# Closing rows, gates and edge sums of a graph network: four stages rewritten as two, in run order

## What was changed

The preparation also counts the edges of each destination and keeps the reciprocals. The rows of tails and of nodes run in one stage, side by side: nodes go in double chunks, whose scaling and closing sum are done by GpSimd, and the closing sum of nodes goes straight to the output. Tails go from the last chunk to the first, and a scan along each partition's run of edges spreads the tail's normalised row to the edges that share it. GpSimd gathers the source rows of the first 14 chunks in that stage, and those of the other 14 in the gates. The gates normalise the gathered rows, read the destination's rows turned from memory, form the sigmoid by logarithm and exponential, sum the messages by a scan along each run, and scatter the sums.

```diff
@@ build
-        run(g, rows(g, "out_edges"))
-        run(g, rows(g, "out"))
-        run(g, gates(g))
-        run(g, aggregate(g, "edge"))
+        with nc.sbuf_tensor("RG", [P, RING * C, D + HEADS], F32) as RG:
+            g["RG"] = RG
+            run(g, tail_rows(g), node_rows(g))
+            run(g, gates(g))
@@ prepare: one more segmented sum, of ones, for the reciprocal counts RC
...
+            sc.total(v, Y, X)
+            v.tensor_scalar(Y[:], Y[:], 1.0, None, ALU.max)
+            v.drain()
+            v.reciprocal(g["RC"][:], Y[:, :, 0])
...
@@ two new functions
+RING = 14
+def node_rows(g):
...
+    def scaled(po, n):
+        k = n % 2
+        po.wait_ge(st["rb"], n + 1)
+        po.wait_ge(st["y"], max(n - 1, 0))
+        po.tensor_tensor(X[:, k].rearrange("p c (h e) -> p c h e", h=HEADS),
+                         R[:, k, :, 0:D].rearrange("p c (h e) -> p c h e", h=HEADS),
+                         over(rb[:, k].unsqueeze(3), [P, C2, HEADS, HC]), ALU.mult).then_inc(st["mu"], 1)
+    def stats(v, n):
+        k = n % 2
+        v.wait_ge(st["mu"], n + 1)
+        v.wait_ge(st["h"], max(n - 1, 0))
+        v.tensor_tensor(X[:, k], X[:, k], A[:, k], ALU.add)
+        v.drain()
+        norm_stats(v, st, X[:, k], small[:, k], S6)
...
+    def sum_y(po, n):
+        k = n % 2
+        po.wait_ge(st["h"], n + 1)
+        po.tensor_tensor(H[:, k], H[:, k], X[:, k], ALU.add).then_inc(st["y"], 1)
...
+    w.on("sync", (load, 0), (store, 4), after=end_sp)
+    w.on("vector", (stats, 2), (shares, 1), (shift, 2))
+    w.on("scalar", (root, 2), (apply, 2))
+    w.on("gpsimd", (sum_y, 3), (scaled, 1))
+def tail_rows(g):
...
+    def gather(po, n):
+        b = n % 4
+        if n >= RING:
+            return
+        if n >= 4:
+            po.wait_ge(got[b], base[f"g{b}"] + 16 * C * (n // 4))
+        for c in range(C):
+            po.indirect_dma_start(out=RG[:, n * C + c, :], out_offset=None, in_=d["res"],
+                                  in_offset=bass.IndirectOffsetOnAxis(ap=g["IDR"][:, R_SRCROW, n * C + c:n * C + c + 1], axis=0),
+                                  bounds_check=g["last_of"][RES], oob_is_err=False).then_inc(got[b], 16)
...
+    def stats(v, m):
+        k, b = m % 2, m % 3
+        v.wait_ge(ld[b], 32 * (m // 3 + 1))
+        v.wait_ge(st["ba"], max(m - 2, 0))
+        v.tensor_scalar(rb[:], R[:, b, :, D:WM], 1.0e-8, None, ALU.add)
+        v.drain()
+        v.reciprocal(rb[:], rb[:])
+        v.drain()
+        v.tensor_tensor(X[:, b].rearrange("p c (h e) -> p c h e", h=HEADS),
+                        R[:, b, :, 0:D].rearrange("p c (h e) -> p c h e", h=HEADS),
+                        over(rb[:].unsqueeze(3), [P, C, HEADS, HC]), ALU.mult)
+        v.drain()
+        v.tensor_tensor(X[:, b], X[:, b], A[:, b], ALU.add)
+        v.drain()
+        norm_stats(v, st, X[:, b], small[:, k], S6)
...
+    def tail_sum(po, m):
+        k, b = m % 2, m % 3
+        po.wait_ge(st["h"], m + 1)
+        po.wait_ge(sb_[k], 16 * (m // 2))
+        po.tensor_tensor(BA[:, k], X[:, b], HD[:, k].rearrange("p e c -> p c e"), ALU.add).then_inc(st["ba"], 1)
+    def spread(v, m):
+        n, k = chunk_of(m), m % 2
+        v.wait_ge(st["ba"], m + 1)
+        v.scalar_tensor_tensor(out=HD[:, k, :, C - 1], in0=SPR[:, 1 - k, :, 0], scalar=F["same_next"][:, n * C + C - 1:n * C + C],
+                               in1=HD[:, k, :, C - 1], op0=ALU.mult, op1=ALU.add)
+        v.drain()
+        v.wait_ge(st["tr"], max(2 * m - 2, 0))
+        v.tensor_tensor_scan(SPR[:, k].rearrange("p e c -> p (e c)")[:, ::-1], FN[:, k].rearrange("p e c -> p (e c)")[:, ::-1],
+                             HD[:, k].rearrange("p e c -> p (e c)")[:, ::-1], 0.0, ALU.mult, ALU.add).then_inc(st["sp"], 1)
...
+    w.on("sync", (load, 0), (store, 4), after=end_sp)
+    w.on("gpsimd", (tail_sum, 2), (gather, 0), before=begin_po, after=end_po)
+    w.on("vector", (stats, 1), (spread, 2), (shift, 1), before=begin_v)
+    w.on("scalar", (turned, 3), (root, 1), (apply, 1), before=begin_act)
+    w.on("tensor", (turn, 2))
 def gates(g):
...
+    def gather(po, n):
+        j = n + RING
+        if j >= ECH:
+            return
+        po.wait_ge(st["xs"], n + 1)
+        for c in range(C):
+            po.indirect_dma_start(out=RG[:, n * C + c, :], out_offset=None, in_=d["res"],
+                                  in_offset=bass.IndirectOffsetOnAxis(ap=IDR[:, R_SRCROW, j * C + c:j * C + c + 1], axis=0),
+                                  bounds_check=g["last_of"][RES], oob_is_err=False).then_inc(got[j % 4], 16)
...
+    def root(act, n):
+        k = n % 2
+        act.wait_ge(st["var"], n + 1)
+        act.activation(small[:, k, 3, :], small[:, k, 1, :], ACT.Ln, bias=g["eps_col"][:], scale=1.0 / D)
+        act.drain()
+    def inverse(act, n):
+        k = n % 2
+        act.activation(small[:, k, 2, :], small[:, k, 3, :], ACT.Exp, scale=-0.5).then_inc(st["root"], 1)
...
+    def logs(act, n):
+        k = n % 2
+        act.wait_ge(st["ab"], n + 1)
+        act.wait_ge(st["u"], max(n - 1, 0))
+        act.activation(LG[:, k], TT[:, k], ACT.Ln, bias=1.0).then_inc(st["lg"], 1)
+    def exponents(v, n):
+        k = n % 2
+        v.wait_ge(st["lg"], n + 1)
+        v.wait_ge(st["sg"], max(n - 1, 0))
+        v.scalar_tensor_tensor(out=SP[:, k], in0=ZB[:, k, :, D:2 * D], scalar=0.0, in1=LG[:, k, :, D:2 * D],
+                               op0=ALU.max, op1=ALU.add)
+        v.scalar_tensor_tensor(out=U[:, k], in0=ZB[:, k, :, 0:D], scalar=0.0, in1=LG[:, k, :, 0:D],
+                               op0=ALU.min, op1=ALU.subtract).then_inc(st["u"], 1)
+    def sigmoids(act, n):
+        k = n % 2
+        act.wait_ge(st["u"], n + 1)
+        act.wait_ge(st["ms"], max(n - 1, 0))
+        act.activation(SG[:, k], U[:, k], ACT.Exp).then_inc(st["sg"], 1)
...
+    def sums(v, n):
         k, i = n % 2, n // 2
+        v.wait_ge(st["sg"], n + 1)
+        v.tensor_tensor(MS[:, k].rearrange("p e c -> p c e"), SG[:, k], SP[:, k], ALU.mult).then_inc(st["ms"], 1)
+        v.drain()
+        v.scalar_tensor_tensor(out=MS[:, k, :, 0], in0=ACC[:, 1 - k, :, C - 1], scalar=F["same_prev"][:, n * C:n * C + 1],
+                               in1=MS[:, k, :, 0], op0=ALU.mult, op1=ALU.add)
+        v.drain()
+        v.wait_ge(st["fp"], n + 1)
+        v.tensor_tensor_scan(ACC[:, k].rearrange("p e c -> p (e c)"), FP[:, k].rearrange("p e c -> p (e c)"),
+                             MS[:, k].rearrange("p e c -> p (e c)"), 0.0, ALU.mult, ALU.add)
+        v.drain()
+        v.wait_ge(sca[k], base[f"sc{k}"] + 16 * C * i)
+        v.tensor_tensor(O[:, k], ACC[:, k].rearrange("p e c -> p c e"),
+                        over(g["RC"][:, n * C:(n + 1) * C].unsqueeze(2), [P, C, D]), ALU.mult).then_inc(st["nm"], 1)
+    def scatter(po, n):
+        k = n % 2
+        po.wait_ge(st["nm"], n + 1)
+        po.wait_ge(lb[n % 3], 16 * (n // 3 + 1))
+        po.tensor_tensor(O[:, k], O[:, k], BA[:, n % 3], ALU.add).then_inc(st["ob"], 1)
+        po.wait_ge(st["ob"], n + 1)
+        for c in range(C):
+            po.indirect_dma_start(out=out, in_=O[:, k, c, :], in_offset=None,
+                                  out_offset=bass.IndirectOffsetOnAxis(ap=IDR[:, R_OUT, n * C + c:n * C + c + 1], axis=0),
+                                  bounds_check=g["last_of"][NP], oob_is_err=False).then_inc(sca[k], 16)
...
-    w.on("sync", (store_base, 1), (load, 1), before=begin_sp, after=end_sp)
-    w.on("gpsimd", (fetch, 0))
-    w.on("tensor", (turn, 1), (multiply, 2), before=begin_pe)
-    w.on("scalar", (to_sbuf, 1), (exps, 2), (store, 3), after=end)
-    w.on("vector", (add_bias, 2), (messages, 3), before=begin_v)
+    w.on("sync", (load, 0), (load_h, 1), (load_base, 3), before=begin_sp)
+    w.on("gpsimd", (scatter, 4), (gather, 1), after=end_po)
+    w.on("tensor", (turn, 2), (multiply, 2), before=begin_pe, after=end_pe)
+    w.on("scalar", (turned, 2), (logs, 3), (root, 1), (inverse, 1), (sigmoids, 4), (flags, 4), (apply, 1), (exps, 2))
+    w.on("vector", (stats, 1), (exponents, 3), (shift, 1), (sums, 4), (add_bias, 2), before=begin_v, after=end_v)
```

More of the change, by code:

```diff
@@ L2014, in attention, with rows_of, load, shares @@
     return w
-def gates(g):
[L2020 to L2023, removed]
-    base = dict(COUNTED)
-    R = st.sb("R", [P, 2, 2 * C, 2 * D])
-    HT = st.sb("HT", [P, 2, C, 2 * P])
+RING = 14
+def node_rows(g):
+    nc, d, out = g["nc"], g["d"], g["out"]
+    st = Stage(nc, "nd", ["ld0", "ld1", "st0", "st1", "rb", "mu", "var", "root", "nb", "h", "y"], [])
+    C2, WM = 2 * C, D + HEADS
+    w = Work(st, NCH // 2)
+    A = st.sb("A", [P, 2, C2, D])
+    R = st.sb("R", [P, 2, C2, WM])
+    X = st.sb("X", [P, 2, C2, D])
+    H = st.sb("H", [P, 2, C2, D])
+    S6 = st.sb("S6", [P, C2, 6])
+    rb = st.sb("rb", [P, 2, C2, HEADS])
+    small = st.sb("small", [P, 2, 5, C2])
+    ld, sto = [st["ld0"], st["ld1"]], [st["st0"], st["st1"]]
+    def rows_of(table, n, first):
```

(294 more changed lines are left out.)

100 lines of the change are left out of this document (56 added, 44 removed).

## What the kernel has to compute

```python
# third layer, its end: softmax weights summed per destination
x = x + res / (norms + 1e-08)              # per head of 24 columns
# fourth layer
h = maximum(layernorm(x), 0)
concat = concatenate([h[src], h[dst], edge_attr])     # 96 + 96 + 64
gates = sigmoid(concat @ W_e + b_e)
messages = softplus(concat @ W_n + b_n)
h_new = segment_sum(gates * messages, dst)
x = x + (h + h_new / clip(edge_count, 1, None))
```

## The kernel as it stood

| | |
|---|---|
| time, median of 3 runs | 5316.47 us (5306.24 to 5323.17) |
| profiled execution, its own time | 5311.92 us |
| span in the profile | 5310.2 us |
| busy: VectorE, GpSimd | 3477.5 us (65%), 3097.9 us (58%) |
| busy: TensorE, ScalarE | 2481.9 us (47%), 2238.1 us (42%) |
| mean granted TensorE clock | 0.683 of full speed |

### Profiler output for the unedited kernel

How to read it: one execution, slowest core, us unless ns; L and a number is a source line. 1 busy time by engine, 2 the same in 40 slices (tenths; PEclk the granted TensorE clock), 3 DMA queues, 4 the chain that set the end, 5 groups by cost and what they waited for, 6 DMA issues and landing times. The chain is left out here.

```text
span 5310.2 us, 60074 instructions
## 1 busy us (share of the span) xinstructions
PE 2481.9 (47%) x14585; PEld 2303.4 (43%) x14585; DVE 3477.5 (65%) x11669; ACT 2238.1 (42%) x5422; POOL 3097.9 (58%) x2653
## 2 busy tenths in 40 slices
PE   3775666588688764333330004765510001444364
PEld 3665656588687653223220003755510001443364
DVE  6885555577678666656656885555547883555685
ACT  3663222122478654424432324655525663444300
POOL 3555777655455128738637854888842225777377
PEclk9999777788888755555555555777865555666665
DMA  6996777688778534448865763444446884445453
GB/s 188 307 303 215 226 228 231 199 282 285 220 234 249 158 114 136 127 123 183 201 202 106 161 167 98 97 98 97 88 108 228 298 311 161 121 121 120 105 156 105
DMA packets 691272, 949.97 MB, mean 179 GB/s; under 512 B 427910, under 2 KB 457488, under 8 KB 690924
## 3 DMA queue, kind: packets, MB, share of 16 engines
q1 hardware_dynamic: 401420, 508.90, 30.3%
q0 software_dynamic: 122560, 193.74, 18.9%
q10 hardware_dynamic: 166944, 243.50, 12.5%
HBM read 514.73 MB, written 433.74 MB: 179 GB/s over the span
## 5 line engine op out<-in xcount | busy, mean ns | idle before, releaser
L1308 POOL DMA_INDIRECT gat_G<-gt,IDR x588 | 792.3, 1348 | 434.2 <-POOLq L75 204.0
L998 POOL DMA_INDIRECT a_gcn_G<-h,IDX x392 | 405.3, 1034 | 359.6 <-PE ps L1068 200.5
L2090 PE MATMUL ps<-ident,gate_R 128*96 128x128 f32 x392 | 89.9, 422 | 867.7 <-DMA gate_R<-hy,IDX 867.7
L2072 POOL DMA_INDIRECT gate_R<-hy,IDX x392 | 405.7, 1035 | 132.6 <-issue 122.0
L2090 PEld LDWEIGHTS ps<-ident,gate_R 128*96 128x96 f32 x392 | 74.9, 199 | 879.3 <-issue 575.9
L1051 ACT ACTIVATE a_gcn_DG<-ident,META 128x128 f32<-128x128 f32 x588 | 181.0, 388 | 647.1 <-DVE a_gcn_S L1029 646.7
L1066 PE MATMUL ps<-a_gcn_S,a_gcn_G 128*96 128x128 f32 x1176 | 284.0, 332 | 219.0 <-DVE a_gcn_S L1029 93.5
L1806 POOL DMA_INDIRECT res<-att_O,IDR x196 | 321.3, 1639 | 96.7 <-issue 56.4
L508 POOL DMA_INDIRECT find_S<-search,find_kc x196 | 199.5, 1018 | 225.5 <-DVE find_kc L502 173.8
L1385 PE MATMUL ps<-ident,gat_N 128*96 128x128 f32 x392 | 96.8, 424 | 481.5 <-DVE gat_N L1361 481.5
L1066 PEld LDWEIGHTS ps<-a_gcn_S,a_gcn_G 128*96 128x96 f32 x1176 | 208.7, 210 | 223.4 <-issue 120.3
(11 more groups left out here) (430 smaller groups left out, 9114.1 us busy)
## 6 DMA issues: line engine op xcount, KB each, us to landing
hx<-r_h_XH ACTq DMA_DIRECT2D x56, 672.0 KB, 4.5
h<-r_h_O ACTq DMA_DIRECT2D x112, 336.0 KB, 4.3
a_gcn_DR<-in_dst_lin SPq DMA_DIRECT2D x84, 448.0 KB, 7.3
hy<-r_out_HY ACTq DMA_DIRECT2D x56, 672.0 KB, 3.0
nr<-gat_N SPq DMA_DIRECT2D x84, 364.0 KB, 4.3
res<-zero_zero SPq DMA_DIRECT2D x85, 350.0 KB
gt<-r_gt_O ACTq DMA_DIRECT2D x56, 364.0 KB
gt<-gat_O SPq DMA_DIRECT2D x56, 364.0 KB, 2.9
```

The source lines that it names most:

```text
L998: po.indirect_dma_start(out=G[:, k, c, :], out_offset=None, in_=table, in_offset=bass.IndirectOffsetOnAxis(ap=rows_of[:, n * C + c:n * C + ...
L1308: po.indirect_dma_start(out=G[:, b, c, :], out_offset=None, in_=table, in_offset=bass.IndirectOffsetOnAxis(ap=index[:, n * C + c:n * C + c ...
L2072: po.indirect_dma_start(out=R[:, k, s * C + c, :], out_offset=None, in_=d["hy"], in_offset=bass.IndirectOffsetOnAxis(ap=g["IDX"][:, column ...
```

## Timing with the edit

Run time went down by 3.5%.

The changed kernel takes 5134.85 us (median of 4 runs, 5115.79 to 5138.33) against 5315.23 us before: a ratio of 0.9654 by the means of the runs, 95% interval 0.9625 to 0.9682; the medians differ by some 180 us. The profiled execution took 5115.79 us, the shortest of the four.

A forecast was written before the change was run, and what follows sets the result against it. VectorE's work with GpSimd's hindrance was to bound the rows stage, GpSimd then VectorE with ScalarE the gates: 565 + 540 + 10 = 1115 us for 1380, so 265 us go. Predicted 5050 us, range 4950 to 5160.

The forecast's parts named there:

- The preparation: Stage ahead of the replaced ones: forecast to grow by some 10 us, an estimate.
- this pacing: Old gates: paced by GpSimd, at 1.37 us for each of 392 row gathers with the gap before it.
- The second new stage: Gates with edge sums: ten turns of 20.4 us, eighteen of about 16 us, 540 us with filling and end.
- The turns that GpSimd paces: Gates while gathers remain: 1.6 + 7 x 1.32 us for scatters, 9.6 us more for gathers, 20.4 us in ten turns.
- The other turns: Eighteen gates turns by VectorE and ScalarE, about 16 us: 5.5 statistics, 5 scan and transposes, the rest gate arithmetic.
- Filling and end: Second new stage: counted with its turns in the forecast of 540 us; 48 us of it.
- the rows stage's turn: First new stage, 28 turns: 18.5 us each, from VectorE's 15 us and possible hindrance; 565 us with filling.
- The hindrance between VectorE and GpSimd: First new stage: the engines may hinder each other, as a 128x7 operation averages 435 ns beside GpSimd's sums.
- VectorE's work: First new stage, each turn: 5.5 + 1.6 + 0.8 us for the tail chunk, 7 us for two node chunks, 15 us.
- The gathers in the rows stage: First new stage: seven gathers in half of the turns, 9.6 us of GpSimd beside its 8.0 us of chunk-sized operations.
- The slower side: GpSimd's 8 us add fully and handovers 3 us each: turns of 26 and 23 us, 5340 us; chance of slower 0.04.

## Looking back

### Why the prediction was right, and where it was off

The forecast was 5050 us in a range of 4950 to 5160, as a sum of two new stages and a little preparation against four stages replaced. The time, 5134.85 us, lies near the top of that range: the gain is some 180 us where 265 were forecast. In what follows a turn is one pass of a stage's pipeline, for one chunk of 7 x 128 edges (and, in the rows stage, two such chunks of nodes).

- **The main cause of the gain is that GpSimd no longer gathers a second row for each edge.** Before, 14 gathers a chunk at about 1.37 us paced the gates. With only the second gather replaced by a plain load in the old kernel, the gates fell from 581.2 to 367.3 us, 214 us, and the kernel from 5293.99 to 5085.86 us (one run). That is more than the 180 us of the whole change; the forecast named this pacing rightly, but did not say that it was worth more than all the rest.
- **The rest of the change costs some 34 us more than it brings.** Edge sums by a scan inside the gates' turns cost 153 us (547.2 us with them, 394.1 without) instead of 294.5 us in a stage of their own: 141 us gained. The new gates without sums are 27 us longer than the old ones with half the gathers, 394.1 against 367.3 us. The rows stage, now with the spreading scan, the turning and half of the gathers, grew from 504.1 to 651.9 us: 148 us lost. 214 + 141 - 27 - 148 = 180 us. How much of the 148 us is the price of doing without the second gather, and how much comes of working off tails and nodes side by side, was not measured.
- **The second new stage was sized well as a total**, 547.2 us for 540. Its parts were off in opposite ways, so that this closeness is luck. The turns that GpSimd paces were forecast at 20.4 us, ten of them, and took 22.8, nine of them, since its scatters took 1.2 us and 0.3 between them rather than 1.32 together and its gathers were stretched too. The other turns were forecast at 16 us, and most took 15.1. Filling and end had 48 us in the forecast and took 79: 53 from the stage's first load to the first scan, 26 from the last scan's start to the end.
- **The step that failed is the rows stage's turn**: forecast 18.5 us and 565 us in all, measured 21 to 22 us in the turns in which GpSimd also gathers, 23.3 to 23.8 us in the others, and 651.9 us. The forecast added up what the engines have to do and left out when the stores leave. In the run order the store of a chunk stood four turns behind its load, on a queue where a load that waits for this turn's variance comes first, while its buffer is wanted again in the same turn. So ScalarE waited 208 us for the output's store and GpSimd 152 us for the base's. With both stores one turn earlier the stage took 578.7 us and the kernel's ratio to before went from 0.9654 to 0.9532; that is 73 of the 87 us by which the stage was longer than forecast.
- **The hindrance between VectorE and GpSimd was named and undersized.** It was seen before as 435 ns for a 128x7 operation; in the rows stage with the stores one turn earlier such an operation took up to 2.99 us, as long as the GpSimd operation beside it. With GpSimd's closing sum of the nodes cut to a fourteenth (and the stores late), one of them fell from 1479 to 168 ns and the stage by 40 us. With the early stores, 6.2 of a turn's 19.3 us are such holds, where the forecast had 3.5 us on top of 15 us of VectorE's work. That work was put too high: VectorE is busy some 18 us of such a turn (187 of 200 us), so without the holds some 12. The two errors offset each other in part, and that 19.3 us is near the forecast's 18.5 is luck. The Trainium skill, "SBUF — State Buffer", section "Who interferes with whom", has VectorE with two inputs in the memory of the partitions and a reading GpSimd operation exclude each other for a whole instruction; the trace agrees, with 2.39 us for a two-input operation on 14 columns beside GpSimd's scaling of 2.46 us.
- **The gathers in the rows stage cost it nothing while the stores were late**: the turns with seven of them were about 2 us shorter than those without. The forecast had put 9.6 us of GpSimd's time on those turns. With the stores one turn earlier they were 0.6 us longer, 19.9 against 19.3.
- **The preparation** was put at 10 us more and cost nothing that the traces show. The first load of the stage after it starts at 40.63 us before and 40.57 us after; the added work fell into a wait of VectorE's for a load, 17.9 us long before and 11.3 us after.
- **The slower side**, 5340 us, asked for 26 us a turn in the rows and 23 in the gates throughout. The rows came within 2.7 us of that in the turns without gathers; the gates only in nine turns. Its sum was too low by its own terms: with the filling that the forecast has in both stages (47 and 48 us) and the preparation, such turns come to some 5410 us.

That the gather rate was the main cause was tested in the old kernel, and the price of the sums in the new one. The 27 us between the two forms of the gates were not taken apart.

### What to carry to other kernels

Before several stages are rewritten as one, take the one suspected cost out of the old kernel: here a plain load in place of half of the gathers, which leaves out that a run's rows come from its tail but is enough for a price, took off more than the whole rewrite. In a pipeline with fixed lags, write down for each buffer the turn in which its store is issued and the turn in which it is filled again; if they are the same, and the queue has a waiting load ahead of the store, the store's landing stands in every turn. Elementwise work moved from VectorE to GpSimd isn't free for VectorE: count each GpSimd operation as one hold of its own length, unless VectorE has work then that a trace shows at its usual time, as the batch statistics here.
